# Weighting v with tokens in the partitions instead of channels in the partitions

## The chip, the cores and the metric

The kernel runs on one core of a Trainium2 chip. The metric is the device time of one execution in microseconds (us). The engines are PE (TensorE, matrix products), DVE (VectorE), ACT (ScalarE), POOL (GpSimd) and SP (SyncE, which here only issues DMA copies). Each engine works through its own list of instructions in order and waits on semaphores that the others raise.

## The reference

One AdaLN block over eight batches b of L = 512 tokens and D = 256 channels (16 heads of 16 channels). What matters here is the sparse attention:

```python
q, k, v = h @ Wq.T + bq, h @ Wk.T + bk, h @ Wv.T + bv        # h: modulated layer norm of x
scores = where(mask, einsum('blhd,bmhd->bhlm', q, k), 0.0) / 4
attn = softmax(scores)                                       # mask: m = l and m = l - 1, l - 2, l - 4, ... l - 256
out = einsum('bhlm,bmhd->blhd', attn, v) @ Wo.T + bo
x = x + gate * out                                           # then a second norm and a quantised 256 x 256 layer
```

A masked score is 0, not minus infinity, so each token gives every far token the same small weight ("rest"), and each of the ten near offsets 0, 1, 2, 4 ... 256 a weight of its own. The output is a sum of ten products (weight of an offset, times v shifted by that offset) plus the rest times the sum of v.

## The kernel before, in words

Everything is software-pipelined over the batches: one pass of a loop (a step b) does the softmax and the ten weighted products of batch b, the ten q-times-k products of batch b+1, the first norm of b+3 and b+2, the output projection and second norm of b-1, the quantisation of b-2 and the last layer of b-3. Each engine's list for a step is written out by hand, and so is SP's list of copies. The two functions with most of the elementwise work on DVE are `qk_product` (L1257) and `pv_product` (L1357); each makes ten products of 128 x 1024 elements or less per step.

Before the change q, k and v have channels in the partitions and tokens along the row, so that a shift by an offset is a column offset (`vT[:, :, 0:L-o]`). The weights, however, come out of the softmax with tokens in the partitions. To bring them to the channels, ACT and DVE split them into a high and a low part (L1067, `softmax_low` L1332), PE turns them (`weight_rows`, L739), ACT copies the rows (L1070), and PE multiplies them with a 0/1 matrix so that the 16 channels of a head get the same weight (`broadcast`, L763, 11 per step). Each broadcast lands in one of two PSUM buffers (`ps45`, `ps67` in turn); DVE multiplies it with `vT` into one of four ring buffers, and POOL adds the ring buffers up (`add`, L530). When the last sum of batch b-1 is there, PE projects it (`project`, L783), straight from `pv_buf`; `project(b-1)` stands ahead of `weight_rows(b)` in PE's list.

SP's copies in a step are 5 to 8: the next input batch `x_in` (512 KB), the residual `x_res`, rows and columns of the modulation, biases, and the stored result. ACT reads a new `x_in` in `sums_before(b+3)` (L955), near the start of its list for step b.

Of the kernel before, what the change touches and what calls it, by code (L numbers as in the profile page):

```python
# [13 lines left out]
P = 128  # L14
HEADS = 16
# [11 lines left out]
def adaln_block(nc, x, wq, bq, wk, bk, wv, bv, wo, bo, wf, bf, cond, wmod, out):  # L27
# [19 lines left out]
    REST = NS  # L47
    SLOTS = NS + 1
    TCOL = L // 2
    CHUNKS = SLOTS // 4  # L50

    ORDER = [0, 1, 2, REST] + list(range(3, NO))
    NORD = len(ORDER)
    REST_AT = ORDER.index(REST)
    SETS = [[0, 1, 2, 3], [4, 5, 6, 7], [8, 9]]

    A, BB, RING = 0, 1, 2
    NRING = 4
    MERGE = NO
    ADDS = [1, 2, 3, 4, 5, 6, MERGE, 7, 8, 9]  # L60
    INTO_A = [2, 4, 6, 7, 8, 9, MERGE]
    NADD = len(ADDS)
    LAST_POOL = [2, 3, 4, 5]
# [12 lines left out]
    with ExitStack() as ctx:  # L76
# [11 lines left out]
        sel_bc = sb("sel_bc", [P, 4, NC, P], F32R)  # L88
# [16 lines left out]

        pv_buf = sb("pv_buf", [P, RING + NRING, NC, L])
        wmod_sb = pv_buf[:, 0:3, :, :].rearrange("p a c l -> p (a c l)").rearrange("p (k n) -> p k n", k=NC)
        mod = pv_buf[0:B, 3:5, :, :].rearrange("p a c l -> p (a c l)")[:, 0:MODS * D].rearrange("b (m n) -> b m n", n=D)
# [3 lines left out]
        rows8 = sb("rows8", [B, NROWS, D])  # L112
# [23 lines left out]
        s_sb = sb("s_sb", [P, L])  # L136
        s2_sb = sb("s2_sb", [P, L])
        d = sb("d", [P, NT, NS, HEADS])

        by_t = ps45[:, :, :].rearrange("p k (t c) -> p (k t) c", c=TCOL)  # L140
        w = by_t[:, :, 0:SLOTS * HEADS].rearrange("p t (s h) -> p t s h", h=HEADS)
        mx, em_ps, z_sum = (by_t[:, :, (SLOTS + i) * HEADS:(SLOTS + i + 1) * HEADS] for i in range(3))
# [5 lines left out]
        w_split = sb("w_split", [P, NT, SLOTS, 2, HEADS], F32R)  # L148
        w_rows = sb("w_rows", [P, CHUNKS, L], F32R)

# [3 lines left out]
        x1 = sb("x1", [P, NX1, NT, D])  # L154
        x1_norm = sb("x1_norm", [P, NT, D])
# [7 lines left out]
        xdT = sb("xdT", [P, NC, L])  # L163
# [6 lines left out]
        gated8, rest8 = (xdT[0:B, i, :].rearrange("b (i c) -> b i c", c=D) for i in range(2))  # L170
# [15 lines left out]
        s_selbc = sem("sel_bc_made")  # L186
# [37 lines left out]
        s_hi = sem("weights_high_part")  # L224
        s_lo = sem("weights_split")
        s_wrp = sem("weight_rows_in_psum")
        s_wr = sem("weight_rows_ready")
        s_bc = sem("weights_broadcast")
        s_acc0 = sem("acc_started")
        s_pv = sem("pv_product_done")  # L230
        s_add = sem("pv_pool_added")
        s_addl = sem("pv_last_dve_added")
        s_wog = sem("wo_gated")
# [16 lines left out]
        CONST_BC = CONST_SUM + 3  # L250
        CONST_ALL = CONST_BC + NO
# [8 lines left out]
        TAIL = LAST - 2  # L260
# [13 lines left out]
        def ring(n):  # L274
            return pv_buf[:, RING + (n - 1) % NRING]

        def adds_before(b, n):
            return NADD * b + ADDS.index(n) + 1

        def last_adds(n):  # L280
            return NADD * LAST + LAST_POOL.index(n) + 1
# [15 lines left out]
        def _(sp):  # L297
# [82 lines left out]
            load_cols(2)  # L380
            load_x(3)
# [12 lines left out]
            for b in STEPS:  # L394
                if b < 0:
                    continue
                if has(b - 2) and has(b - 1):
                    load_rows_mod(b - 1)
                if has(b - 3) and has(b - 2):
                    load_row_gb(b - 2)  # L400
                if has(b - 1) and has(b):
                    load_bias_att(b)
                    load_x_res(b)
                if has(b) and has(b + 1):
                    load_row_ga(b + 1)
                if has(b + 3):
                    load_cols(b + 3)
                if has(b + 4):
                    load_x(b + 4)
                if has(b - 3) and has(b - 2):  # L410
                    load_bias_ffn(b - 2)
                if has(b - 3):
                    store(b - 3)
# [18 lines left out]
        def _(pool):  # L432
# [24 lines left out]
            nc.gpsimd.memset(sel_bc_f[:, :, :, :], 0.0).then_inc(s_const, 1)  # L457
            for part in range(2):

                pool.wait_ge(s_const, CONST_SUM + 1 + part)  # L460
                v = sel_bc_f[:, :, :, :].rearrange("p s c (g k) -> p s (c g) k", k=DH)
                nc.gpsimd.affine_select(out=v, in_=v, compare_op=ALU.not_equal, fill=1.0, base=-16 * part,
                                        pattern=[[-32, 4], [-1, HEADS], [0, DH]],
                                        channel_multiplier=1).then_inc(s_const, 1)
            for n in range(1, NO):
                nc.gpsimd.memset(prod[:, n, :, 0:OFFS[n]], 0.0).then_inc(s_const, 1)
            nc.gpsimd.tensor_tensor(fold[:, :], ident[:, 0:P // 2], ident[:, P // 2:P], ALU.add).then_inc(s_const, 1)
# [49 lines left out]
            def add(b, n):  # L517

                i = ADDS.index(n)
                to_a = n in INTO_A  # L520
                o = 0 if n == MERGE else OFFS[n]
                if n != MERGE:
                    pool.wait_ge(s_pv, NO * b + n + 1)
                if to_a:
                    pool.wait_ge(s_acc0, b + 1)
                if i:
                    pool.wait_ge(s_add, NADD * b + i)
                dst = pv_buf[:, A if to_a else BB, :, o:L]
                src = pv_buf[:, BB] if n == MERGE else ring(n)
                nc.gpsimd.tensor_tensor(dst, dst, src[:, :, o:L], ALU.add).then_inc(s_add, 1)  # L530

            def add_last(n):

                pool.wait_ge(s_pv, NO * LAST + n + 1)
                if n == LAST_POOL[0]:
                    pool.wait_ge(s_acc0, LAST + 1)
                else:
                    pool.wait_ge(s_add, last_adds(n) - 1)
                o = OFFS[n]
                dst = pv_buf[:, A, :, o:L]  # L540
                nc.gpsimd.tensor_tensor(dst, dst, ring(n)[:, :, o:L], ALU.add).then_inc(s_add, 1)

            for b in STEPS:
# [6 lines left out]
                if has(b):  # L550
                    gate_projection(b)
                if has(b) and b != LAST:
                    add(b, ADDS[0])
                if has(b + 3):
                    rstd_before(b + 3)
                if has(b) and b != LAST:
                    for n in ADDS[1:3]:
                        add(b, n)
                    if has(b - 1):
                        rstd_after(b - 1)  # L560
                    for n in ADDS[3:]:
                        add(b, n)
            modulate(pool, nc.gpsimd, LAST - 2)
            gate_ffn(LAST - 3)
            gate_projection(LAST)
            add_last(2)
            add_last(3)
# [10 lines left out]
        def _(pe):  # L578
# [17 lines left out]
            def weight_transposes(i):  # L596
# [7 lines left out]
                ps = (ps01, ps67, ps45, ps45, ps23)[i]  # L604
# [49 lines left out]
            def q_rows(b):  # L654
# [5 lines left out]
                else:  # L660
                    pe.wait_ge(s_prod, NO * b)
                for j in range(NC):
# [6 lines left out]
            def v_rows(b, j):  # L669

                if b == 0:
                    pe.wait_ge(s_wTe, 3)
                    pe.wait_ge(s_k, NC)
                else:
                    pe.wait_ge(s_wr, CHUNKS * (b - 1) + (3, 2)[j])
                for k in range(NC):
                    mm = nc.tensor.matmul(ps23[:, j, :], wT[:, 2, k, P * j:P * j + P], hT[:, k, :],  # L677
                                          start=(k == 0), stop=(k == NC - 1))
                mm.then_inc(s_vp, 1)

            def head_sums(b, which):
# [15 lines left out]
                else:  # L697
# [5 lines left out]
                    if b > 3:  # L703
                        pe.wait_ge(s_outb, 2 * (b - 3))
# [8 lines left out]
            def scores_by_token(b):  # L713
# [3 lines left out]
                else:  # L717
                    pe.wait_ge(s_pv, NO * (b - 1) + NO - 1)
# [9 lines left out]
            def weight_rows(b, j):  # L728
                if j == 0:
                    pe.wait_ge(s_lo, b + 1)  # L730
                    if has(b - 3):
                        pe.wait_ge(s_xdT, b - 2)
                    if b == 1:
                        pe.wait_ge(s_wTe, 5)
                if j == 2:
                    pe.wait_ge(s_wr, CHUNKS * b + 1)
                dst = ps23[:, j % 2, :]
                for t in range(NT):
                    mm = nc.tensor.transpose(  # L739
                        dst[:, P * t:P * t + P],  # L740
                        w_split[:, t, 4 * j:4 * j + 4, :, :].bitcast(F32).rearrange("p s a h -> p (s a h)"),
# [745 lines left out]
```

## Time and profile before

| | us |
|---|---|
| median of two runs (421.96 to 425.53) | 423.75 |
| the profiled execution | 425.43 |
| its span, first to last instruction | 423.7 |
| PE busy | 336.9 (80%) |
| DVE busy | 319.9 (75%) |
| POOL busy | 256.4 (61%) |
| ACT busy | 192.5 (45%) |
| mean granted TensorE clock, of full speed | 0.886 |

The engines' lists overlap, so busy shares do not add up. What a step costs is read from the distance between two softmaxes, and what holds a step from the waits inside it. The span is 1.7 us shorter than the time; the rest lies around it.

### The profile page before, as it was taken

The numbers are of one execution on the slowest core, as the hardware profiler recorded it, in microseconds if no ns is written. First come the engines' busy times: TensorE is split into PE (matmuls) and PEld (weight loads), VectorE is DVE, ScalarE is ACT, GpSimd is POOL, SyncE is SP. The second block draws the span as 40 slices with busy tenths as digits, with TensorE's granted clock in tenths as the row PEclk, the third lists the DMA queues.
The fourth block names the chain that finished last, engine by engine and source line by source line (L and its number), as shares of the span: only waits on it lengthen the run. The fifth ranks groups of instructions, "written<-read, shape, count | busy, mean of one in ns | idle before, by whom it ended". The sixth has DMA issues, their size and how long they took to land. (4 is left out here: it accounts for less than half of the span.)

```text
span 423.7 us, 4379 instructions
## 1 busy us (share of the span) xinstructions
PE 336.9 (80%) x1367; PEld 185.6 (44%) x1367; DVE 319.9 (75%) x362; ACT 192.5 (45%) x501; POOL 256.4 (61%) x172
## 2 busy tenths in 40 slices
PE   4599879979976797679977997899777957659466
PEld 1333344446335433454455444544442435337244
DVE  6329769797964997588898889788978786695661
ACT  1468755317741784167356733463345134511220
POOL 8100528924697559945996599559959972880310
PEclk9699989969996999599989998999896959588886
DMA  7701210102010101020303010301030111002211
GB/s 222 204 0 52 70 48 2 50 0 62 3 49 24 63 3 49 9 92 0 101 0 99 2 50 1 101 2 50 0 101 0 51 37 51 1 5 83 57 55 50
DMA packets 20313, 20.09 MB, mean 47 GB/s; under 512 B 3041, under 2 KB 18738, under 8 KB 20290
## 3 DMA queue, kind: packets, MB, share of 16 engines
q1 hardware_dynamic: 20290, 19.81, 14.9%
q8 instruction: 11, 0.18, 0.2%
q14 instruction: 12, 0.10, 0.1%
HBM read 15.53 MB, written 4.27 MB: 47 GB/s over the span
## 5 line engine op out<-in xcount | busy, mean ns | idle before, releaser
L530 POOL TENSOR_TENSOR pv_buf<-pv_buf 128x1022 f32<-128x1022 f32 (+4 forms) x70 | 158.2, 2259 | 43.5 <-DVE pv_buf L1357 35.0
L1357 DVE TENSOR_TENSOR pv_buf<-ps,vT 128x1024 f32<-128x1024 f32 (+4 forms) x80 | 88.4, 1108 | 21.6 <-PE ps L763 15.8
L1257 DVE TENSOR_TENSOR prod<-ps,kT 128x1024 f32<-128x1024 f32 (+4 forms) x80 | 87.3, 1108 | 15.7 <-PE ps L665 15.7
L763 PE MATMUL ps<-w_rows,sel_bc 128*128 128x512 f32 x176 | 75.1, 511 | 20.9 <-DVE pv_buf L1357 17.7
L783 PE MATMUL ps<-wo_g,pv_buf 128*128 128x256 f32 x144 | 49.0, 514 | 13.9 <-POOL pv_buf L530 13.9
L763 PEld LDWEIGHTS ps<-w_rows,sel_bc 128*128 128x128 f32 x176 | 30.6, 199 | 55.8 <-DVE pv_buf L1357 27.4
L783 PEld LDWEIGHTS ps<-wo_g,pv_buf 128*128 128x128 f32 x144 | 37.9, 269 | 26.7 <-issue 18.9
L832 PE MATMUL ps<-wf_g,xdT 128*128 128x256 f32 x128 | 37.5, 444 | 0.0
L1070 ACT ACTIVATE w_rows<-ps 128x512 fp32r<-128x512 f32 x24 | 13.5, 596 | 49.9 <-PE ps L739 49.9
L650 PE MATMUL ps<-hT,wT 128*128 128x512 f32 x64 | 32.4, 637 | 3.7 <-ACT hT L1011 3.7
L694 PE MATMUL ps<-prod,sel_sum 128*32 128x512 f32 x256 | 32.1, 624 | 0.6 <-DVE prod L1257 0.6
L665 PE MATMUL ps<-hT,wT 128*128 128x512 f32 x64 | 31.7, 618 | 0.0
L513 POOL TENSOR_TENSOR rstd<-var,minus_half 128x4 f32<-128x4 f32 x8 | 9.1, 1132 | 36.5 <-ACT var L995 21.7
L1263 DVE TENSOR_TENSOR x<-ps,x_res 128x1024 f32<-128x1024 f32 x8 | 9.8, 1225 | 27.6 <-PE ps L783 27.6
L832 PEld LDWEIGHTS ps<-wf_g,xdT 128*128 128x128 f32 x128 | 26.7, 220 | 8.2 <-issue 4.5
L677 PE MATMUL ps<-hT,wT 128*128 128x512 f32 x64 | 30.2, 597 | 0.0
L1295 DVE TENSOR_TENSOR outb<-ps,x 128x512 f32<-128x512 f32 x16 | 10.9, 687 | 22.0 <-PE ps L832 22.0
L506 POOL TENSOR_TENSOR rstd<-var,minus_half 128x4 f32<-128x4 f32 x8 | 8.3, 1033 | 30.5 <-ACT var L968 27.5
L947 ACT ACTIVATE x_norm<-x,shift,rstd 128x256 f32<-128x256 f32 x32 | 16.5, 587 | 17.1 <-POOL shift L515 17.1
L1055 ACT ACTIVATE q<-zq,tie 128x1024 fp8e4<-128x1024 f32 x8 | 9.2, 1148 | 32.5 <-DVE zq L1279 19.3
L489 POOL TENSOR_TENSOR wo_g<-wT,row_ga 128x512 f32<-128x512 f32 x8 | 10.2, 1276 | 21.9 <-PE ps L783 17.4
L807 PE MATMUL ps<-ident,zq 128*128 128x128 f32 x64 | 9.7, 299 | 15.9 <-DVE zq L1285 15.9
(141 smaller groups left out, 561.0 us busy)
## 6 DMA issues: line engine op xcount, KB each, us to landing
x_in<-in_L_attn_x SPq DMA_DIRECT2D x8, 512.0 KB, 3.6
x_res<-in_L_attn_x SPq DMA_DIRECT2D x8, 512.0 KB, 3.9
out_x<-outb SPq DMA_DIRECT2D x7, 512.0 KB, 3.0
rows_mod<-mod_rows SPq DMA_DIRECT2D x8, 256.0 KB, 3.1
pv_buf<-in_L_wmod SPq DMA_DIRECT2D x1, 1024.0 KB, 8.0
row_ga<-mod_rows SPq DMA_DIRECT2D x8, 128.0 KB, 3.6
row_gb<-mod_rows SPq DMA_DIRECT2D x8, 128.0 KB, 3.2
pv_buf<-in_L_wmod SPq DMA_DIRECT2D x1, 512.0 KB, 4.4
```

Source lines behind the costliest of these rows:

```text
L530: nc.gpsimd.tensor_tensor(dst, dst, src[:, :, o:L], ALU.add).then_inc(s_add, 1)
L650: mm = nc.tensor.matmul(ps23[:, j, :], wT[:, 1, k, P * j:P * j + P], hT[:, k, :], start=(k == 0), stop=(k == NC - 1))
L665: mm = nc.tensor.matmul(ps01[:, j, :], wT[:, 0, k, P * j:P * j + P], hT[:, k, :], start=False, stop=(k == NC - 1))
L677: mm = nc.tensor.matmul(ps23[:, j, :], wT[:, 2, k, P * j:P * j + P], hT[:, k, :], start=(k == 0), stop=(k == NC - 1))
L694: mm = nc.tensor.matmul(ps23[32 * g:32 * g + 32, 1, :], sel_sum[:, which, c, :], prod[:, n, c, :], start=(c == 0 and which == 0), stop=(c ...
L763: mm = nc.tensor.matmul(ps[:, c, :], sel_bc[:, s % 4, c, :], w_rows[:, s // 4, :], start=True, stop=True)
L783: mm = nc.tensor.matmul(ps67[:, k2, col:col + D], pv_buf[:, part, k, P * t:P * t + P], wo_g[:, k, :], start=False, stop=last and t % 2 == ...
L832: mm = nc.tensor.matmul(ps23[:, bank, col:col + D], xdT[:, k, P * t:P * t + P], wf_g[:, k, :], start=False, stop=(t % 2 == 1 and k == NC - 1))
L947: ins = nc.scalar.activation(dst[:, t, :], src[:, t, :], ACT.Identity, scale=rstd[:, t:t + 1], bias=shift[:, t:t + 1])
L1070: nc.scalar.activation(w_rows[:, j, :], ps23[:, j % 2, :], ACT.Copy).then_inc(s_wr, 1)
L1257: nc.vector.tensor_tensor(prod[:, n, :, o:L], ps01[:, :, o:L], kT[:, b % 2, :, 0:L - o], ALU.mult).then_inc(s_prod, 1)
L1357: nc.vector.tensor_tensor(dst[:, :, o:L], ps[:, :, o:L], vT[:, b % 2, :, 0:L - o], ALU.mult).then_inc(s_pv, 1)
```

## The change

The products with v are made with tokens in the partitions, where the weights already are. So the split, the turning and the broadcasts of the weights go, with their PSUM traffic. In their place:

- DVE reads the weights where the softmax left them (`w` in `ps45`), with stride zero over the 16 channels of a head (`pv_product`).
- v is produced with tokens in the partitions (`v_rows`). A shift by 128 or 256 tokens is a shift by whole tiles of the row. A shift by 1 to 64 tokens moves data between partitions, and is made by DMA: for each of these seven offsets o, two copies per batch (`shift_v`), one of 128 - o partitions of 4,096 bytes and one of o partitions of 3,072 bytes, from `v_base` to `v_shift`. All are issued by SP, among the others. There is one buffer for each offset, so a copy for batch b waits until the product of that offset in batch b-1 is done.
- The rest term is folded away: h is centred over the tokens (`centre_h` on ACT), so v has no mean, and the mean comes back as a bias (`v_means`, `evacuate_attention`).
- The sum is turned back to channels by eight PE transposes (`attention_transposes`) and copied by ACT before `project`.
- POOL adds nine products instead of ten, the last layer uses other PSUM banks (`ps67`), and several lists are in another order.

```diff
+            def shift_v(b, n):
+                i, o = SHIFTED.index(n), OFFS[n]
+                sp.wait_ge(s_v, NC * (b + 1))
+                if b > 0:
+                    sp.wait_ge(s_pv, NO * (b - 1) + n + 1)
+                sp.dma_start(v_shift[o:P, i, :, :], v_base[0:P - o, b % 2, :, :]).then_inc(s_shift[i][0], 16)
+                sp.dma_start(v_shift[0:o, i, 1:NT, :], v_base[P - o:P, b % 2, 0:NT - 1, :]).then_inc(s_shift[i][1], 16)
...
-            def v_rows(b, j):
+            def v_rows(b):
+                pe.wait_ge(s_hcen, b + 1)
...
+                            mm = nc.tensor.matmul(ps23[:, k2, col:col + D], h_cen[:, k, P * t:P * t + P],
+                                                  wT[:, 2, k, :], start=(t % 2 == 0 and k == 0),
...
+            def attention_transposes(b):
+                pe.wait_ge(s_vm, b + 1)
...
+                    pe.wait_ge(s_add, NADD * (b + 1))
...
-            def weight_rows(b, j):
-                if j == 0:
-                    pe.wait_ge(s_lo, b + 1)
...
-            def broadcast(b, k):
...
-                    mm = nc.tensor.matmul(ps[:, c, :], sel_bc[:, s % 4, c, :], w_rows[:, s // 4, :],
-                                          start=True, stop=True)
...
+            def centre_h(b):
+                act.wait_ge(s_hT, NC * (b + 1))
...
+                for c in range(NC):
+                    ins = nc.scalar.activation(h_cen[:, c, :], hT[:, c, :], ACT.Identity, bias=h_off[:, c:c + 1])
...
             def evacuate_v(b):
                 if b > 1:
                     act.wait_ge(s_pv, NO * (b - 1))
-                    act.wait_ge(s_acc0, b - 1)
...
-            def softmax_low(b):
-                dve.wait_ge(s_hi, b + 1)
...
             def pv_product(b, n):
...
+                if n in SHIFTED:
+                    i = SHIFTED.index(n)
...
+                    dve.wait_ge(s_shift[i][0], 16 * b + 16)
+                    dve.wait_ge(s_shift[i][1], 16 * b + 16)
+                    v_n = v_shift[:, i, :, :]
+                else:
+                    v_n = v_base[:, b % 2, 0:NT - t, :]
+                weights = w[:, t:NT, SLOT[n], :].unsqueeze(3).broadcast_to([P, NT - t, HEADS, DH])
...
                 if main:
-                    high_part_and_rows(b)
+                    evacuate_v(b + 1)
                 if norm1:
                     squares_before(b + 3)
-                if main:
-                    evacuate_v(b + 1)
-                    start_acc(b)
+                if has(b - 1):
+                    evacuate_attention(b - 1)
```

SP's list for one full step, in the middle of the program, reads before:

```order
L339 DMA rows_mod<-mod_rows 128x512
L344 DMA row_gb<-mod_rows 128x256
L354 DMA bias_att<-gated_biases 3x256
L363 DMA x_res<-in_L_attn_x 128x4x256
L349 DMA row_ga<-mod_rows 128x256
```

and now, for the same place (the sizes are partitions by elements of 4 bytes; the copies into `v_shift` are those of batch b+1):

```order
L358 DMA v_shift<-v_base 127x1024
L359 DMA v_shift<-v_base 1x16x48
L358 DMA v_shift<-v_base 126x1024
L359 DMA v_shift<-v_base 2x768
L322 DMA cols<-mod_cols 128x4
L358 DMA v_shift<-v_base 124x1024
L359 DMA v_shift<-v_base 4x768
L342 DMA bias_att<-gated_biases 3x256
L351 DMA x_res<-in_L_attn_x 128x4x256
L358 DMA v_shift<-v_base 120x1024
L359 DMA v_shift<-v_base 8x768
L337 DMA row_ga<-mod_rows 128x256
```

In the rest of that list the copies of 112 and 96 partitions follow, then `x_in` of the next batch, then the copy of 64. So the input batch moved behind six of the seven shifted copies.

ACT's list for a full step now begins so (q is the quantised row, em and score_buf belong to the softmax of batch b, x_in is batch b+3, v_base is batch b+1):

```order
L1007 ACTIVATE q<-zq,tie 128x1024
L1012 ACTIVATE em<-mx 128x64
L1014 ACTIVATE ps<-score_buf 128x4x176
L888 ACTIVATE dump,sum<-x_in 128x256 x4
L999 ACTIVATE w_raw<-ps 128x512 x2
L974 ACTIVATE v_base<-ps 128x512 x2
```

The sums over `x_in` (L888) stand ahead of the copy of v out of PSUM (L974), on which all of `shift_v` waits; before the change they stood ahead of it too, with the weight rows between them.

## Rows read from the trace of the kernel before

**Rows 1.** Busy time of each engine in stretches: four steps and the end.

```profile
core 0: us, PE busy (x) PEld busy (x) DVE busy (x) ACT busy (x) POOL busy (x), PEclk, DMA share, GB/s
211.60:253.00 41.40, 36.25 (x162) 20.57 (x162) 35.10 (x39) 24.16 (x66) 31.75 (x18) 0.96 0.12 39
295.00:339.00 44.00, 36.10 (x151) 19.17 (x150) 37.22 (x39) 15.81 (x40) 37.12 (x20) 0.88 0.11 37
339.00:393.00 54.00, 37.54 (x130) 25.45 (x130) 39.41 (x40) 16.55 (x38) 28.44 (x14) 0.75 0.11 35
393.00:423.70 30.70, 18.00 (x61) 11.92 (x60) 15.60 (x26) 5.27 (x9) 4.62 (x4) 0.76 0.18 56
```

**Rows 2.** Line L1305, the first instruction of each softmax: durations, first and last start.

```profile
L1305 DVE TENSOR_REDUCE ps<-ps x8: 886/887/900, 46.1 to 339.2; 128x64 f32<-128x704 f32 x8
```

**Rows 3.** Timeline of a step: start, duration, engine, line, operation [idle before].

```profile
216.71 1.26 POOL L530 TENSOR_TENSOR pv_buf<-pv_buf 128x512 f32<-128x512 f32 x1 [0.17 <-POOL pv_buf L530]
...
218.12 5.18 PE L783 MATMUL ps<-wo_g,pv_buf 128*128 128x256 f32 x16 [1.58 <-POOL pv_buf L530]
...
223.13 1.04 PE L739 MATMUL ps<-ident,w_split 128*128 128x128 f32 x8
...
224.51 0.71 PE L763 MATMUL ps<-w_rows,sel_bc 128*128 128x512 f32 x2 [0.34 <-ACT w_rows L1070]
...
225.26 1.22 DVE L1357 TENSOR_TENSOR pv_buf<-ps,vT 128x1024 f32<-128x1024 f32 x1 [0.70 <-PE ps L763]
...
227.53 1.21 DVE L1357 TENSOR_TENSOR pv_buf<-ps,vT 128x1022 f32<-128x1022 f32 x1
...
228.82 2.36 POOL L530 TENSOR_TENSOR pv_buf<-pv_buf 128x1022 f32<-128x1022 f32 x1 [3.62 <-DVE pv_buf L1357]
```

**Rows 4.** Groups by line and shape: busy us, mean ns of one, idle before.

```profile
L763 PE MATMUL ps<-w_rows,sel_bc 128*128 128x512 f32 x176 | 75.1, 511 | 20.9 <-DVE pv_buf L1357 17.7 <-ACT w_rows L1070 2.7 <-ACT pv_buf L1046 0.4
...
L1295 DVE TENSOR_TENSOR outb<-ps,x 128x512 f32<-128x512 f32 x16 | 10.9, 687 | 22.0 <-PE ps L832 22.0
...
L1357 DVE TENSOR_TENSOR pv_buf<-ps,vT 128x1024 f32<-128x1024 f32 x8 | 9.8, 1225 | 6.5 <-PE ps L763 6.5
...
L1332 DVE TENSOR_TENSOR w_split<-ps,w_split 128x768 fp32r<-128x768 f32 x8 | 7.6, 949 | 0.9 <-ACT w_split L1067 0.9
```

**Rows 5.** Groups by line and shape of ACT's work around the copy of v.

```profile
L955 ACT ACTIVATE dump<-x_in 128x256 f32<-128x256 f32 x28 | 11.2, 401 | 0.4 <-DMA x_in<-in_L_attn_x 0.4
...
L1037 ACT ACTIVATE xdT<-ps 128x512 f32<-128x512 f32 x16 | 8.6, 591 | 18.7 <-PE ps L807 18.7
```

**Rows 6.** DMA queues, and copies with size and median us from issue to landing.

```profile
DMA packets 20313, 20.09 MB, mean 47 GB/s; under 512 B 3041, under 2 KB 18738, under 8 KB 20290
...
x_in<-in_L_attn_x SPq DMA_DIRECT2D x8, 512.0 KB, 3.6
...
bias_att<-gated_biases SPq DMA_DIRECT2D x8, 1.5 KB
...
cols<-mod_cols SPq DMA_DIRECT2D x7, 2.0 KB, 1.6
```

**Rows 7.** The stretch in which the rows of 4,096 bytes of `wmod` are loaded.

```profile
9.00:11.00 2.00, 1.94 (x10) 0.86 (x8) 1.90 (x5) 0.00 (x0) 0.98 (x3) 1.00 1.07 398
```

**Rows 8.** SP's timeline at the program's start: start, duration, copy.

```profile
38.89 0.34 SPq L334 DMA_DIRECT2D cols<-mod_cols  x1
...
50.84 0.33 SPq L349 DMA_DIRECT2D row_ga<-mod_rows  x1
...
54.86 0.27 SPq L359 DMA_DIRECT2D bias_ffn<-gated_biases  x1
```

**Rows 9.** Timeline: the last copy of v in one step, the softmax after it.

```profile
230.07 0.69 ACT L1027 ACTIVATE vT<-ps,bias_cols 128x512 f32<-128x512 f32 x1 [0.67 <-PE ps L677]
...
254.15 0.89 DVE L1305 TENSOR_REDUCE ps<-ps 128x64 f32<-128x704 f32 x1
```

**Rows 10.** DVE's timeline of the last batch: its wait for the projection of batch 6.

```profile
352.49 1.22 DVE L1263 TENSOR_TENSOR x<-ps,x_res 128x1024 f32<-128x1024 f32 x1 [3.20 <-PE ps L783]
```

More of the change, by code:

```diff
@@ L46, in adaln_block @@
     NS = 11
-    REST = NS
-    SLOTS = NS + 1
     TCOL = L // 2
[L50 to L54, printed above, removed]
     SETS = [[0, 1, 2, 3], [4, 5, 6, 7], [8, 9]]
[L57 to L63, printed above, removed]
+    SHIFTED = [n for n in range(NO) if 0 < OFFS[n] < P]
+    RING, NRING = 2, 4
+    NADD = NO - 1
+    LAST_POOL = [3, 4, 5]
     LAST_DVE = [1, 6, 7, 8, 9]
@@ L169, in adaln_block @@
         sgn, mag = outb[0:B, 0:2, :], outb[0:B, 2:4, :]
-        gated8, rest8 = (xdT[0:B, i, :].rearrange("b (i c) -> b i c", c=D) for i in range(2))
+        gated8, rest8 = h2[0:B, 0:2, :], h2[0:B, 2:4, :]
         s_cond = sem("condition_loaded")
@@ L211, in adaln_block @@
         s_k = sem("k_ready")
+        s_hoff = sem("h_mean_ready")
+        s_hcen = sem("centred_h_ready")
         s_vp = sem("v_in_psum")
         s_v = sem("v_ready")
+        s_shift = [[sem(f"v_{part}_shifted_by_{OFFS[n]}") for part in ("inside_tile", "across_tiles")] for n in SHIFTED]
         s_prod = sem("qk_products_ready")
@@ L380, in _ @@
             load_cols(2)
+            for n in SHIFTED:
+                shift_v(0, n)
             load_x(3)
@@ L392, in _ @@
             load_bias_ffn(0)
[L394 to L397, printed above, removed]
+            for b in range(LAST):
+                if has(b - 2):
                     load_rows_mod(b - 1)
-                if has(b - 3) and has(b - 2):
+                if has(b - 3):
                     load_row_gb(b - 2)
-                if has(b - 1) and has(b):
+                shift_v(b + 1, 1)
+                shift_v(b + 1, 2)
+                if has(b + 3):
+                    load_cols(b + 3)
+                shift_v(b + 1, 3)
+                if has(b - 1):
                     load_bias_att(b)
                     load_x_res(b)
[L404 to L407, printed above, removed]
+                shift_v(b + 1, 4)
+                load_row_ga(b + 1)
+                shift_v(b + 1, 5)
+                shift_v(b + 1, 6)
+                if has(b - 3):
+                    load_bias_ffn(b - 2)
                 if has(b + 4):
                     load_x(b + 4)
-                if has(b - 3) and has(b - 2):
-                    load_bias_ffn(b - 2)
+                shift_v(b + 1, 7)
                 if has(b - 3):
@@ L456, in _ @@
             assert n == CONST_SUM
[L457 to L464, printed above, removed]
             for n in range(1, NO):
                 nc.gpsimd.memset(prod[:, n, :, 0:OFFS[n]], 0.0).then_inc(s_const, 1)
+            for i, n in enumerate(SHIFTED):
+                nc.gpsimd.memset(v_shift[0:OFFS[n], i, 0, :], 0.0).then_inc(s_const, 1)
             nc.gpsimd.tensor_tensor(fold[:, :], ident[:, 0:P // 2], ident[:, P // 2:P], ALU.add).then_inc(s_const, 1)
@@ L550, in _ @@
                 if has(b):
-                    gate_projection(b)
-                if has(b) and b != LAST:
-                    add(b, ADDS[0])
+                    add(b, 1)
+                    add(b, 2)
                 if has(b + 3):
                     rstd_before(b + 3)
[L556 to L562, printed above, removed]
+                if has(b):
+                    add(b, 3)
+                    gate_projection(b)
+                    add(b, 4)
+                    add(b, 5)
+                    add(b, 6)
+                if has(b - 1):
+                    rstd_after(b - 1)
+                if has(b):
+                    add(b, 7)
+                    add(b, 8)
+                    add(b, 9)
             modulate(pool, nc.gpsimd, LAST - 2)
             gate_ffn(LAST - 3)
+            add_last(3)
             gate_projection(LAST)
-            add_last(2)
-            add_last(3)
             rstd_after(LAST - 1)
@@ L717, in scores_by_token @@
                 else:
-                    pe.wait_ge(s_pv, NO * (b - 1) + NO - 1)
+                    pe.wait_ge(s_d, b)
+                if b == 2:
+                    pe.wait_ge(s_wTe, 5)
+                if has(b - 2):
+                    pe.wait_ge(s_x1, b - 1)
+                if has(b - 4):
+                    pe.wait_ge(s_outb, 2 * (b - 3))
                 for t in range(NT):
@@ L776, in project_bias @@
                                      bias_att[:, :].unsqueeze(1).broadcast_to([NSPLIT, 2, D]), start=True, stop=False)
-            def project_part(part, last):
+                pe.wait_ge(s_wog, b + 1)
                 for t in range(NT):
@@ L782, in project_part @@
                     for k in range(NC):
[L783 to L793 removed]
+                        mm = nc.tensor.matmul(ps67[:, k2, col:col + D], attnT[:, k, P * t:P * t + P],
+                                              wo_g[:, k, :], start=False, stop=(t % 2 == 1 and k == NC - 1))
+                mm.then_inc(s_yp, 1)
             def xd_transposes(b):
@@ L877, in _ @@
                     weight_transposes(3)
-                if main:
-                    broadcast(b, 7)
+                if b == 1:
+                    weight_transposes(4)
                 if pre:
@@ L902, in _ @@
             xd_transposes(LAST - 3)
+            v_means(LAST - 1)
+            attention_transposes(LAST - 1)
             project(LAST - 1)
-            weight_rows(LAST, 0)
-            weight_rows(LAST, 1)
-            broadcast(LAST, 0)
-            weight_rows(LAST, 2)
-            for k in range(1, 8):
-                broadcast(LAST, k)
             ffn(LAST - 3, 0)
-            broadcast(LAST, 8)
             ffn(LAST - 3, 1)
-            broadcast(LAST, 9)
-            broadcast(LAST, 10)
+            v_means(LAST)
             xd_transposes(LAST - 2)
-            project_bias(LAST)
-            pe.wait_ge(s_wog, B)
-            pe.wait_ge(s_add, last_adds(LAST_POOL[-1]))
-            project_part(A, False)
             ffn(LAST - 2, 0)
-            pe.wait_ge(s_addl, len(LAST_DVE))
-            project_part(BB, True)
             ffn(LAST - 2, 1)
+            attention_transposes(LAST)
+            project(LAST)
             xd_transposes(LAST - 1)
@@ L1010, in h_modulated @@
                     mod_cols = cols
+                if has(b - 4):
+                    act.wait_ge(s_vmp, b - 3)
                 nc.scalar.activation(hT[:, c, :], ps23[:, c, :], ACT.Identity, scale=mod_cols[:, NC + c:NC + c + 1],
-                                     bias=mod_cols[:, c:c + 1]).then_inc(s_hT, 1)
+                                     bias=mod_cols[:, c:c + 1],
+                                     accum_out=h_sum[:, b % 4, c:c + 1]).then_inc(s_hT, 1)
+            def centre_h(b):
+                act.wait_ge(s_hT, NC * (b + 1))
+                if b > 0:
+                    act.wait_ge(s_vp, NC * b)
+                    act.wait_ge(s_hcen, b)
+                nc.scalar.activation(h_off[:, :], h_sum[:, b % 4, :], ACT.Copy, scale=-1.0 / L).then_inc(s_hoff, 1)
+                act.wait_ge(s_hoff, b + 1)
+                for c in range(NC):
+                    ins = nc.scalar.activation(h_cen[:, c, :], hT[:, c, :], ACT.Identity, bias=h_off[:, c:c + 1])
+                ins.then_inc(s_hcen, 1)
             def evacuate_k(b, j):
@@ L1079, in _ @@
             evacuate_k(0, 0)
-            act.wait_ge(s_const, CONST_BC)
-            nc.scalar.activation(sel_bc[:, :, :, :], sel_bc_f[:, :, :, :], ACT.Copy).then_inc(s_selbc, 1)
+            centre_h(0)
             sums_before(1)
@@ L1087, in _ @@
             h_modulated(1, 0)
+            centre_h(1)
             sums_before(2)
@@ L1116, in _ @@
                     h_modulated(b + 2, 0)
+                    evacuate_k(b + 2, 1)
+                    evacuate_k(b + 2, 0)
+                    centre_h(b + 2)
                 if has(b - 1):
                     sums_after(b - 1)
-                if ahead:
-                    evacuate_k(b + 2, 1)
-                    evacuate_k(b + 2, 0)
+                if b == 1:
+                    evacuate_weight(4)
                 if has(b - 1):
@@ L1136, in _ @@
                     norm_before(2)
+                if has(b - 1):
+                    norm_after(b - 1)
             quantised(LAST - 3)
@@ L1403, in _ @@
                 qk(4)
+                if has(b - 1):
+                    residual(b - 1)
                 pv(4)
```

392 lines of the change are left out of this document (161 added, 231 removed).

## The prediction, made before the change was run

> **What bounds the kernel now.** First the distance between softmaxes [rows 2]: seven steps lie between 46.1 and 339.2, so one step costs 293.1/7 = 41.9 us, and the end behind the last softmax 423.7 - 339.2 = 84.5. Then the table by stretches [rows 1]: in a full step of 41.4 us no engine is full; DVE works 35.1, PE 36.25, POOL 31.75. DVE is the nearest to a bound and still idles 6.3. The timeline of a step [rows 3] shows what takes that time, a loop: POOL's last add of batch b-1, PE's `project`, which waited 1.58 us for it and holds PE for 5.18, then `weight_rows`, the row copies, the first broadcast, DVE's first and second product, and only then POOL's first add of batch b, after 3.62 us of idle. The other waits of DVE are those for the broadcasts and 2.75 us per step for the last layer (22.0/8) [rows 4].
>
> **What is removed.** Eleven broadcasts per step, 75.1/8 = 9.4 us of PE [rows 4], with the eight transposes of the weights and ACT's split; 0.95 us of DVE (`softmax_low`); one of POOL's ten adds; and the loop itself, as no broadcast stands behind `project` any more.
>
> **What is added on the engines.** A v product is still one DVE instruction that reads PSUM. Its lower bound is no change (1.225 us [rows 4]). The upper bound is double. The nearest row with a strided read of PSUM is the softmax's reduce, 704 elements in 0.887 us [rows 2], 1.26 ns per element against 1.20 for the product: stride costs next to nothing there, so I take nothing. The seven products of offsets 1 to 64 become full width, 2 x 127 elements more, 0.3 us. DVE per step: 35.1 - 0.95 + 0.3 = 34.4. On PE the new `v_rows` has about the columns of the old; eight transposes cost about what the eight of `weight_rows` did; PE falls to some 27 of a step and bounds nothing. ACT gains `centre_h` and the copy of the turned sum, three to four instructions of 0.59 us [rows 5]; it works 24 of 41 us [rows 1], so these are hidden except where ACT stands in a chain, below.
>
> **The copies.** Fourteen more DMAs per step on SP's queue move 7 x 128 rows of 4,096 bytes less 127 x 1,024 bytes, 3.54 MB a step. DMA has a share of 0.12 now [rows 1]. Spread over 16 engines the copies would take 8.9 us of a step at 398 GB/s [rows 7], and would be hidden. So the question is how they are spread. The count of small packets answers it [rows 6]: of 3,041, 1,920 are the 16-byte pieces of `cols` (7 x 128) and of the whole column table (1,024). The remaining 1,121 are 64 x 16 + 97. The program has 64 copies of 128 partitions, and 26 of 1, 2, 3 or 8 partitions, whose partitions add up to 97. That is one small packet for each engine that a copy uses, with 16 engines for 128 partitions, 8 for 8, 3 for 3 (`bias_att`). An even deal fits all of it: the engines get equal numbers of partitions. Then 112, 96 and 64 partitions give 16 engines 7, 6 and 4 rows each, 120 give 15 engines 8, 126 give 14 engines 9, 124 give 4 engines 31, and 127, which is prime, gives one engine all 127. (The Trainium skill, "DMA: Bandwidth & Descriptors", in the section on why a DMA increments its semaphore by 16, states it so, with 127 partitions on one engine; no copy of before has 127.)
>
> The engine that takes part in all of them gets 127 + 9 + 31 + 8 + 7 + 6 + 4 = 192 rows of 4,096 bytes per batch, and the rest waits behind. What does a row cost? In the stretch in which rows of the same size are loaded, all 16 engines are busy at 398 GB/s [rows 7]: 24.9 GB/s each, 165 ns a row. The upper bound is from `x_in`: 512 KB in 3.6 us, less the 1.6 that the 2 KB copy takes anyway [rows 6], is 16.4 GB/s an engine, 250 ns for 4,096 bytes. The lower is that the copies cost the step nothing (rival A). I take 165, from rows of the same size. (The same page's specification of some 27 GiB/s per engine would make it an estimated 141 ns, and the sum below some 401 us; the trace's 165 decides.)
>
> **The new loop.** `x_in` stands behind the copies of 127, 126, 124, 120, 112 and 96 partitions in SP's list, and ACT's sums over `x_in` stand ahead of its copy of v for the next batch, which starts the next 127. So as long as inputs are loaded a step cannot be shorter than:
> - on that engine 188 rows x 0.165 = 31.0; six rows of 3,072 bytes, 0.7; `x_res` and `x_in`, 1.5 each (between 32 KB at 24.9 GB/s = 1.3 and 3.6 - 1.6 = 2.0); `row_ga` 0.3: 35.0
> - from the last byte to the landing 1.6 [rows 6]
> - ACT: four sums of 0.4 = 1.6, two copies of 0.59 = 1.2, v's two 1.2 [rows 5], waits between 0.3
>
> Together 40.9, say 41 us, against 41.9 before. DVE (34.4) and POOL lie beneath. What was a loop over PE and POOL has become one over a single DMA engine, nearly as long.
>
> **The sum.** (1) The first v: the columns are issued at 38.89 [rows 8], `centre_h` adds 1.4: 40.3. (2) The first 192 rows, 31.7, with 1.2 of small rows, 1.5 of `x_in` and 1.6 to land: `x_in` of batch 3 at 76.3. (3) Behind it the modulation rows queue up, which now take 4.0 from `row_ga` to `bias_ffn` (50.84 to 54.86) [rows 8], so the copy of v of batch 1 is done at 80.5. (4) Four more loops of 41: v of batch 5 at 244.5. (5) From v's copy to the softmax of that batch 24.1 before (230.07 to 254.15) [rows 9]; there is no `project` of 5.2 ahead now, but the q-k products come later behind the products that wait for copies: bounds 23 and 31, I take 28, softmax 5 at 272.5. (6) Two steps without an input, bound by DVE: between 34.4 and 34.4 + 2.75, I take 35.5; softmax 7 at 343.5, 4.3 later than before. (7) The end, 84.5: DVE's wait of 3.2 for the projection [rows 10] and `softmax_low` fall away, the last sum's turn comes back; bounds 0 and -8, I take -4.5. Span 343.5 + 80 = 423.5, time 425.2 with the 1.7 around it, against 425.4 of the profiled execution. That execution lies 1.7 above the median of 423.75; so **424 us**, no difference to speak of.
>
> The path holds 192 + 4 x 188 = 944 rows, so each 10 ns of a row moves the time by 9.4 us, or 2.2%.
>
> **The rivals.**
> - A, the copies are hidden (they spread over the engines after all, in shares like 8, 8 ... 7, which the count of packets would allow too). Then the steps are 35.5 from the first: 46.1 + 7 x 35.5 + 80 + 1.7 = 376 us. For it: their 8.9 us fit four times into a step. Against it: the 97 also fits, more simply, the even deal. Chance 0.13.
> - B, one engine, but its rows are cheaper, as 15 others are idle then and the source is not HBM: 155 ns and less give 415 and less; 145 gives 405. Below 138 the loop is under 36 and A's time is approached. Nothing of before shows an engine alone. Chance 0.24.
> - C, slower: one engine, rows dearer. From 174 ns on the time is over 2% up: 944 x 0.009 = 8.5. At 185 it is 443; at the bound of 250, 504. For it: `x_in`'s 250; a copy from SBUF to SBUF takes its bytes from and to the same partitions' side; and any wait between one copy and the next counts seven times a step. Against: the rows in question are of 4,096 bytes, not 1,024. Chance 0.22.
> - D, slower: the strided read doubles the product, 9 to 10 x 1.2 = 11 us more DVE a step, 45: 46.1 + 7 x 45 + 82 = 443. Against: the reduce's 0.887. Chance 0.04.
> - The clock alone: granted 0.96 in a busy step and 0.75 in the end [rows 1], where PE works 37.5 of 54 us. With longer waits it may fall earlier; PE has 14 us of slack per step now, so this moves only the end, by 1 to 3 us, and is no case of its own.
>
> **How the numbers follow.** My own case, 415 to 432, has 0.37: rows of 156 to 173 ns. A and B are faster by over 2% (0.37), C and D slower (0.26); 2% is about what a measurement of this kernel can tell from no change. The range leaves out A's 0.13 and about 0.07 above: down to B's 150 ns less some 10 for bounds (5) and (7), 398; up to C's 186 ns, 444. The likeliest case's own range is 415 to 432.
>
> **What would show it.** The 127-partition copy landing some 22 us after its issue and the 112 one, were it alone, in about 3; `x_in` landing 35 us behind the first shift instead of 3.6; ACT idle before its sums (L888), ended by `x_in`; softmaxes 41 us apart up to batch 5 and about 35.5 behind; DVE idle before the products of small offsets, ended by `v_shift`; the products themselves at about 1.2 us; the mean DMA share low in spite of it. Landings of about 3 us for the 127 copy would prove A, and steps of 45 with DVE busy throughout D. If step times agree but a chain ends in POOL or PE, the step named "the new loop" is wrong though the total may be right.

## The result, and the profile after

| | us | ratio to before |
|---|---|---|
| before, median of 10 runs (420.83 to 426.63) | 424.93 | 1 |
| changed kernel, median of 11 runs (439.33 to 443.78) | 442.11 | 1.0418 [1.0378, 1.0457] |
| profiled execution of the changed kernel, its span | 440.89, 439.2 | |

The ratios, here and below, are those of the mean times over the fast runs. The change made the kernel 4.2% slower, although it takes work off every compute engine. Its page shows that first: PE is busy 292.7 us where it was 336.9, DVE 310.3 instead of 319.9, POOL 241.1 instead of 256.4, in a longer span.

```profile
span 439.2 us, 4268 instructions
...
PE 292.7 (67%) x1271; PEld 175.9 (40%) x1271; DVE 310.3 (71%) x347; ACT 182.9 (42%) x500; POOL 241.1 (55%) x168
...
DMA packets 28881, 48.40 MB, mean 110 GB/s; under 512 B 4449, under 2 KB 20146, under 8 KB 28858
```

So waiting has grown. The summed waits of the changed kernel name it: ACT stood 84.6 us, in five waits, before its sums over `x_in`. Before the change that line waited 0.4 us [rows 5].

```profile
ACT dump L888 <- DMA x_in<-in_L_attn_x: 84.6, 5, 28.3
...
DVE pv_buf L1303 <- DMA v_shift<-v_base: 15.0, 4, 8.6
```

One turn of the loop, in the SP and ACT timelines: v of batch 2 is copied until 123.90, the copy of 127 partitions is issued at 123.93, `x_in` of batch 5 at 153.81, and ACT's sums can start at 165.22, 41.3 us after the first shift. So 29.9 us of the 41.3 pass before `x_in` is issued at all, while SP works through its list with issues as long as 7.88 us, and 11.4 behind its issue. The copy of v for batch 3 follows at once.

```profile
122.85 1.05 ACT L974 ACTIVATE v_base<-ps 128x512 f32<-128x512 f32 x2
```

```profile
123.93 0.70 SPq L358 DMA_DIRECT2D v_shift<-v_base  x1
124.67 7.88 SPq L359 DMA_DIRECT2D v_shift<-v_base  x1
...
153.81 0.62 SPq L318 DMA_DIRECT2D x_in<-in_L_attn_x  x1
```

```profile
165.22 0.42 ACT L888 ACTIVATE dump<-x_in 128x256 f32<-128x256 f32 x1 [11.65 <-DMA x_in<-in_L_attn_x]
...
166.83 1.06 ACT L974 ACTIVATE v_base<-ps 128x512 f32<-128x512 f32 x2
```

The stretches from softmax to softmax answer to [rows 1]: four with inputs still loading, two without, and the end. Columns: length, then PE, PEld (PE's weight loads), DVE, ACT and POOL busy, the granted clock, the DMA share (mean busy share of the 16 DMA engines), GB/s.

```profile
97.18:150.68 53.50, 28.04 (x133) 17.64 (x132) 30.75 (x35) 21.30 (x64) 24.94 (x15) 0.78 0.39 112
150.68:195.24 44.56, 31.94 (x129) 18.02 (x128) 33.25 (x34) 20.67 (x63) 27.05 (x16) 0.76 0.41 118
195.24:238.54 43.30, 33.15 (x156) 20.62 (x156) 35.71 (x36) 23.32 (x67) 30.88 (x18) 0.88 0.37 109
238.54:283.46 44.92, 32.60 (x155) 20.47 (x156) 35.81 (x37) 23.09 (x67) 31.00 (x18) 0.85 0.42 126
283.46:319.49 36.03, 31.77 (x158) 18.64 (x158) 35.72 (x37) 17.61 (x45) 29.72 (x16) 1.00 0.43 128
319.49:355.51 36.02, 27.49 (x134) 17.04 (x133) 35.71 (x38) 13.37 (x35) 29.72 (x16) 0.91 0.42 126
355.51:439.20 83.69, 49.57 (x172) 35.60 (x172) 53.09 (x64) 21.07 (x48) 34.81 (x18) 0.69 0.28 84
```

As soon as no `x_in` is loaded, a step takes 36.03 us and DVE is busy for 35.72 of it. With `x_in` it takes 43 to 45, and 53.5 at first, where the longer start works through. What the copies cost per row can be read from short stretches of the same turn: 127 to 133 us, where the copy of 127 partitions runs alone, from 134 on, where the copies issued behind it run on other engines, 137 to 145, where some four engines are busy, and 162 to 165, up to the landing of `x_in`, where only one still works.

```profile
127.00:133.00 6.00, 6.00 (x27) 4.80 (x26) 0.00 (x0) 2.79 (x6) 2.93 (x3) 0.68 0.06 26
134.00:137.00 3.00, 3.00 (x10) 1.71 (x9) 2.15 (x2) 0.43 (x1) 1.27 (x1) 1.00 0.59 171
137.00:142.00 5.00, 3.54 (x23) 1.11 (x21) 5.00 (x6) 3.94 (x14) 4.57 (x2) 1.00 0.27 80
142.00:145.00 3.00, 2.31 (x24) 0.67 (x24) 3.00 (x4) 2.94 (x13) 2.58 (x2) 1.00 0.24 92
146.00:152.00 6.00, 4.07 (x14) 3.13 (x15) 1.93 (x5) 3.97 (x9) 5.63 (x6) 0.66 0.82 230
154.00:157.00 3.00, 3.00 (x8) 1.00 (x7) 2.86 (x5) 0.00 (x0) 2.65 (x2) 0.87 0.90 220
162.00:165.00 3.00, 0.00 (x0) 0.00 (x0) 3.00 (x3) 0.00 (x0) 2.84 (x2) 1.00 0.07 25
```

A share of 0.06 is one engine of 16; it moves 26 GB/s, which is 4,096/26 = 157 ns a row. A share of 0.82 is 13.1 engines; 230/13.1 = 17.5 GB/s each, or 234 ns for 4,096 bytes; at 0.90 it is 268. Loads of `x_res` and `x_in` in rows of 1,024 bytes run in these two stretches as well, so they are no pure price of a shifted row; one without such loads, from the first experiment, is below (225 ns). At 0.27 the same working gives 221 ns, at 0.24 it gives 171: rows are dearer at times with only four engines at work.

### The profile page after: what moved, and what is told of

The parts are those of the page before. It is cut to its first block and busy times, and to the rows that moved or that the text cites. A ratio compares the mean times of both kernels' runs of the same rounds, so it can differ in the third digit from the quotient of the medians.

```text
span 439.2 us, 4268 instructions
## 1 busy us (share of the span) xinstructions
PE 292.7 (67%) x1271; PEld 175.9 (40%) x1271; DVE 310.3 (71%) x347; ACT 182.9 (42%) x500; POOL 241.1 (55%) x168
## 2 busy tenths in 40 slices
DMA packets 28881, 48.40 MB, mean 110 GB/s; under 512 B 4449, under 2 KB 20146, under 8 KB 28858
## 5 line engine op out<-in xcount | busy, mean ns | idle before, releaser
L520 POOL TENSOR_TENSOR pv_buf<-pv_buf 128x1024 f32<-128x1024 f32 (+2 forms) x63 | 141.5, 2246 | 61.2 <-DVE pv_buf L1303 56.0
L1303 DVE TENSOR_TENSOR pv_buf<-v_shift,ps 128x1024 f32<-128x1024 f32 x56 | 67.9, 1212 | 21.4 <-DMA v_shift<-v_base 15.0
L888 ACT ACTIVATE dump<-x_in 128x256 f32<-128x256 f32 x28 | 11.3, 403 | 84.6 <-DMA x_in<-in_L_attn_x 84.6
L803 PE MATMUL ps<-wf_g,w_raw 128*128 128x256 f32 x128 | 37.7, 445 | 2.2 <-POOL wf_g L494 2.2
L768 PE MATMUL ps<-wo_g,w_raw 128*128 128x256 f32 x128 | 38.7, 469 | 0.0
L702 PE MATMUL ps<-ident,pv_buf 128*128 128x128 f32 x64 | 13.1, 371 | 35.3 <-ACT v_mean L982 35.3
L641 PE MATMUL ps<-hT,wT 128*128 128x512 f32 x64 | 33.2, 668 | 3.8 <-ACT hT L946 3.8
L768 PEld LDWEIGHTS ps<-wo_g,w_raw 128*128 128x128 f32 x128 | 30.0, 240 | 10.7 <-issue 5.2
L657 PE MATMUL ps<-hT,wT 128*128 128x512 f32 x64 | 33.5, 648 | 0.0
L803 PEld LDWEIGHTS ps<-wf_g,w_raw 128*128 128x128 f32 x128 | 26.8, 220 | 10.6 <-issue 4.1
L674 PE MATMUL ps<-wT,h_cen 128*128 128x256 f32 x128 | 29.0, 380 | 0.0
L966 ACT ACTIVATE kT<-ps,bias_cols 128x512 f32<-128x512 f32 x16 | 11.0, 687 | 41.3 <-PE ps L641 41.3
L1303 DVE TENSOR_TENSOR pv_buf<-v_base,ps 128x1024 f32<-128x1024 f32 (+2 forms) x24 | 22.3, 950 | 5.8 <-POOL pv_buf L520 3.9
L674 PEld LDWEIGHTS ps<-wT,h_cen 128*128 128x128 f32 x128 | 23.9, 190 | 5.2 <-issue 2.3
## 6 DMA issues: line engine op xcount, KB each, us to landing
x_in<-in_L_attn_x SPq DMA_DIRECT2D x8, 512.0 KB, 11.3
x_res<-in_L_attn_x SPq DMA_DIRECT2D x8, 512.0 KB, 14.9
```

Source lines behind the costliest of these rows:

```text
L520: nc.gpsimd.tensor_tensor(dst, dst, ring(b, n)[:, t:NT, :], ALU.add).then_inc(s_add, 1)
L641: mm = nc.tensor.matmul(ps23[:, j, :], wT[:, 1, k, P * j:P * j + P], hT[:, k, :], start=(k == 0), stop=(k == NC - 1))
L657: mm = nc.tensor.matmul(ps01[:, j, :], wT[:, 0, k, P * j:P * j + P], hT[:, k, :], start=False, stop=(k == NC - 1))
L674: mm = nc.tensor.matmul(ps23[:, k2, col:col + D], h_cen[:, k, P * t:P * t + P], wT[:, 2, k, :], start=(t % 2 == 0 and k == 0), stop=(t % 2 ...
L702: mm = nc.tensor.transpose(ps67[:, c, P * t:P * t + P], pv_buf[:, b % 2, t, P * c:P * c + P], ident[:, :])
L768: mm = nc.tensor.matmul(ps67[:, k2, col:col + D], attnT[:, k, P * t:P * t + P], wo_g[:, k, :], start=False, stop=(t % 2 == 1 and k == NC - 1))
```

## The experiments

Theory: the rows that pile up on one DMA engine hold back `x_in`, and ACT's order makes a loop of it. Rivals: the volume of the copies, issuing on SP's queue, the stride-zero read, or the rest of the change.

**Spreading the three uneven copies.**

```diff
-sp.dma_start(v_shift[o:P, i, :, :], v_base[0:P - o, b % 2, :, :]).then_inc(s_shift[i][0], 16)
+first = 112 if o < 8 else P - o
+sp.dma_start(v_shift[o:o + first, i, :, :], v_base[0:first, b % 2, :, :]).then_inc(s_shift[i][0], 16)
+if first < P - o:
+    sp.dma_start(v_shift[o + first:P, i, :, :], v_base[first:P - o, b % 2, :, :]).then_inc(s_shift2[i], 16)
```

> The copies of 127, 126 and 124 partitions are each made as two: 112 partitions, which the even deal gives to 16 engines with 7 rows each, and the rest of 15, 14 or 12, one row per engine. Bytes are unchanged, three copies more per step. Theory (one DMA engine's queue is the loop): that engine has 49 rows a step instead of 192, x_in lands within some 10 us, no wait of ACT for x_in is left, steps fall from 44 to the 36 that the last two steps show, and the time is 43.5 + 7 x 36 + 84 + 2 = 382 us (375 to 395). Rival (what costs is the volume of 3.5 MB a step between partitions, whatever engine carries it): steps stay above 42, 430 to 445 us. Rival (issuing on SP's queue costs): three more copies make it slower than 442.

Measured: 372.44 us, ratio to before 0.8754 [0.8711, 0.8796]. That is 70 us less than the changed kernel, with the same bytes and three copies more per step: neither the volume nor the number of copies to issue was the cost. It is also below the expected 375 to 395. The first softmax starts at 43.2 and the last at 290.7, so a step is 35.4 on average and not 36, and the end behind it takes 81.2 and not 84. In a late step DVE is busy 35.70 of 36.01 us. ACT still waits 8.9 us for `x_in`, in two waits at the start, where none were expected. Its median landings, against 11.3 and 14.9 us for `x_in` and `x_res` in the changed kernel:

```profile
x_in<-in_L_attn_x SPq DMA_DIRECT2D x8, 512.0 KB, 5.3
x_res<-in_L_attn_x SPq DMA_DIRECT2D x8, 512.0 KB, 3.6
```

```profile
218.72:254.73 36.01, 30.31 (x155) 18.11 (x154) 35.70 (x38) 17.58 (x44) 29.72 (x16) 1.00 0.52 143
```

From 235 to 237 us only shifted copies run in it: 0.85 x 16 = 13.6 engines at 247/13.6 = 18.2 GB/s each, or 225 ns a row, where one engine alone needs 157.

```profile
235.00:237.00 2.00, 2.00 (x8) 1.20 (x7) 1.97 (x3) 0.00 (x0) 1.07 (x1) 1.00 0.85 247
```

This version beats both kernels.

**No copies at all.** `shift_v` issues nothing and the products of offsets 1 to 64 read `v_base`.

> All fourteen copies into v_shift are left out; the products of offsets 1 to 64 read v_base unshifted, at the same size. So everything else of the change is timed by itself. Theory (the copies are all that makes it slower): steps of 35 to 37, time 375 to 385, and products at 1.2 us. Rival (reading weights from PSUM with stride zero, or the turned sum before the projection, costs the step): over 400 us.

Measured: 372.21 us, in a single run, below the expected 375 to 385. The copies are all that made the change slower, and spread over the engines they cost nothing that this run can show (372.44 against 372.21). Without them the end, from the last softmax (290.9) to the end of the span (370.5), is 79.6 us. The stride-zero read costs nothing either: in the changed kernel the product takes 1212 ns, before 1225 [rows 4].

```profile
L1303 DVE TENSOR_TENSOR pv_buf<-v_shift,ps 128x1024 f32<-128x1024 f32 x56 | 67.9, 1212 | 21.4 <-DMA v_shift<-v_base 15.0 <-POOL pv_buf L520 6.2
```

**28 rows fewer on the engine.** As the first, but

```diff
-first = 112 if o < 8 else P - o
+first = 97 if o == 1 else P - o
```

> Only the copy of 127 partitions is cut, into 97 (a prime: one engine by the even deal) and 30 (15 engines, two rows each). The lowest engine gets 28 rows less of about 130. Theory (the loop is that engine's rows, 0.159 us each): 28 x 0.159 = 4.5 us less per loop, five such loops, 442 - 22 = 420 us (415 to 426), the steps still bound by x_in's landing at 39 to 40 us. Rival (one engine is not the bound, or another wait would take over at once): 436 to 444. Rival (the cost is the mere existence of a copy on one engine, not its rows): 380 to 442, no telling by rows.

Measured: 421.13 us, 0.9951 [0.991, 0.9993] of before, 21.0 less than the changed kernel where 22 were expected. So rows count, not the mere presence of an uneven copy. Where the time was saved differs from the expectation: v's copies are (241.63 - 76.48)/4 = 41.3 apart, against (256.74 - 78.66)/4 = 44.5 in the changed kernel, 3.2 less and not 4.5, and no run shows why; another 3 us came from the end (80.7 us behind the last softmax instead of 83.7), where no product of the last batch waits for a copy any more.

**The engine alone.** From batch 1 on the lowest engine gets its rows and the others next to nothing.

```diff
-sp.dma_start(v_shift[o:P, i, :, :], v_base[0:P - o, b % 2, :, :]).then_inc(s_shift[i][0], 16)
+rows = {1: 127, 2: 17, 4: 31, 8: 0, 16: 17, 32: 0, 64: 0}[o] if b else P - o
+...  # dma_start of that many partitions, or of 64 bytes
```

> From batch 1 on the lowest engine gets the same 4,096-byte rows as in the changed kernel, but the other engines get almost none: 127 partitions (one engine), 31 instead of 124, 17 and 17 instead of 126, 120, 112, 96 and 64; by the even deal a prime above 16 lies on one engine. The copies of offsets 8, 32 and 64 shrink to 64 bytes. So the number of copies is the same, bytes are missing, and the products read partly stale data. Theory (rows alone cost 0.159 us, and the 5.8 us by which the engine's 40 us exceed 34.2 come from the other engines' copies running at the same time): distance of v's copies 44.4 - 5.8 = 38.6 in four loops, 442 - 23 = 419 us (412 to 426). Rival (the excess is a cost per copy, or idle gaps of the engine): distance stays at 44, 438 to 444.

Measured: 429.95 us, 12.2 less than the changed kernel, between the theory's 412 to 426 and the rival's 438 to 444. v's copies are (246.65 - 80.47)/4 = 41.5 us apart, 3.0 less than in the changed kernel, where 5.8 were expected, although 192 rows lie ahead of `x_in` here and 188 there. So the other engines' copies at the same time cost the loop some 3 us, and not all that I had put down to them. What is left, 41.5, is close to what the prediction worked out for the loop (41). A stretch of this run in which that engine is almost alone, to be set beside the two above:

```profile
127.00:133.00 6.00, 6.00 (x28) 4.93 (x27) 0.00 (x0) 2.79 (x6) 2.36 (x2) 0.79 0.06 27
138.00:144.00 6.00, 3.85 (x40) 0.93 (x32) 6.00 (x7) 5.90 (x24) 5.50 (x3) 1.00 0.07 29
```

**Only the 127 cut.** As the first, with `112 if o == 1 else P - o`; 126 and 124 partitions stay on 14 and 4 engines.

> Only the copy of 127 partitions is cut, into 112 and 15; 126 and 124 stay on 14 and 4 engines. The lowest engine keeps 8 + 9 + 31 + 8 + 7 + 6 + 4 = 73 rows a step, some 12 to 16 us. Theory (its rows matter only until they fit under DVE's step of 36): as with all three cut, 370 to 377 us. Rival (each uneven copy costs): half way, 385 to 415.

Measured: 385.42 us, 0.9103 [0.9041, 0.9166]: above the theory's 377 and at the lower edge of the rival's range. The steady steps are indeed 36 us, but the first batches are not: ACT still waits 29.3 us for `x_in`, in four waits, and the softmax of batch 4 starts at 194.6 instead of 182.7. My reading is that the inputs are wanted sooner than every 36 us at the start, and that the rows still unevenly spread make them late there; which of the two uneven copies does it was not tested.

```profile
ACT dump L892 <- DMA x_in<-in_L_attn_x: 29.3, 4, 11.5
```

**Breaking the loop in ACT's list.**

```diff
-if norm1:
-    sums_before(b + 3)
 if has(b - 3):
     evacuate_xd(b - 3)
 if main:
     evacuate_v(b + 1)
+if norm1:
+    sums_before(b + 3)
```

> ACT's sums over x_in stand behind its copy of v instead of ahead of it; all copies as in the changed kernel. So v of the next batch no longer waits for x_in, which stands behind six shifted copies. Theory (loop through x_in, with one engine's 39 to 40 us of packets a step as the bound beneath it): steps fall from 44.4 to about 40, time 422 us (415 to 430). Rival (the loop through ACT is the whole cost): steps of 36, 385 to 400. Rival (ACT's order does not matter because products wait for the copies anyway and the engine was never idle): 438 to 444.

Measured: 430.39 us, 1.0128 [1.0073, 1.0182]; expected were 422 (415 to 430). The first loop fell away, v of batch 1 is copied by 58.2 instead of 79.7. But from there to batch 5 (244.4) it is 46.5 us a step and not 40: 8 of the 21 us are lost again. ACT still stood 46.1 us for `x_in`, now behind its copy of v and ahead of the rest of its list. The order of ACT's list is not the main cause, as changing it gave back 12 us of 70; it sets which work waits for `x_in`.

**`x_in` from ACT's queue.**

```diff
-                if has(b + 4):
-                    load_x(b + 4)          # SP's list
+                if b >= 0 and has(b + 4):  # end of ACT's step
+                    act.wait_ge(s_xnorm, b + 4)
+                    act.dma_start(x_in[:, :, :], x[b + 4].rearrange("(t p) d -> p t d", p=P)).then_inc(s_xin, 16)
```

> The loads of x_in for batches 4 to 7 are issued from ACT's queue, at the end of ACT's step, instead of from SP's, behind six shifted copies; copies unchanged. Theory (a queue of its own lets x_in pass the rows that wait on the engine; the engine's 34 to 40 us per step then remain as the bound): ACT's wait for x_in shrinks below 20 us in all, steps of 36 to 40, 400 to 425 us. Rival (the engine takes all rows in order of issue, whichever queue they come from): 436 to 444, x_in landing 20 us and more after its issue.

Measured: 429.68 us, 1.0123 [1.0086, 1.0159], above the theory's 425 and below the rival's 436. From batch 1 to 5 v's copies are (230.42 - 79.22)/4 = 37.8 apart, as expected. But ACT's wait for `x_in` fell to 53.3 us and not below 20; 29.0 of it is the first wait, for an `x_in` that SP still issues. That `x_in` passed the rows is not shown either: it landed 11.4 us after its issue (median), as late as in the changed kernel (11.3). It was issued earlier, 20.7 us behind the first shift of batch 2 (112.53 to 133.24) instead of 29.9. The time came back as other waits: DVE for `v_shift`, and PE's weight loads 25.0 us for a bias row, and the end took 425.5 - 337.9 = 87.6. SP fell behind as well: v of batch 3 was copied by 147.5, and its first shift was issued at 154.18.

```profile
ACT dump L886 <- DMA x_in<-in_L_attn_x: 53.3, 5, 29.0
...
DVE pv_buf L1304 <- DMA v_shift<-v_base: 26.4, 9, 8.9
PEld ps L760 <- DMA bias_att<-gated_biases: 25.0, 5, 9.7
```

## Why the prediction was right or wrong

The time, 442.1, lies inside the range (398 to 444) and near its upper edge; the likeliest case, no difference, did not come, and slower had only 0.26. The mechanism was found, one of its terms was too small.

- **The deal: right.** Small packets rose from 3,041 to 4,449, by 1,408. The even deal gives, per batch, 1 + 14 + 4 + 15 + 16 + 16 + 16 = 82 engines for the seven large copies and 16 + 2 + 4 + 8 + 16 + 16 + 16 = 78 for the small ones (the single partition goes as 16 pieces of 192 bytes): 8 x 160 = 1,280, and 8 x 16 = 128 pieces. 1,280 + 128 = 1,408, exactly. The rule of the Trainium skill ("DMA: Bandwidth & Descriptors", on why a DMA increments its semaphore by 16) agrees: the copy of 127 runs at a share of 0.06, one engine.
- **The price of a row alone: right, within 5%.** 157 ns in the trace, 165 taken from [rows 7]. The some 27 GiB/s of the Trainium skill ("DMA: Bandwidth & Descriptors", "Specifications"), an estimated 141 ns, were too fast here.
- **The new loop: mis-sized.** Four loops took 44.5 each, not 41: 14.1 us of the 15.7 by which the span was missed (439.2 for 423.5). The failed term is "188 rows x 0.165 = 31.0": it took a row at one price, whatever else runs. A row costs 157 ns alone and 225 with 13.6 engines at work on shifted copies, and from 10 us behind the first shift (134 us, share 0.59) the engine's rows run beside those of others. Without the others' copies the loop is 41.5, so 3 us of the missing 3.5 come from them; that they come by way of dearer rows is read from the stretches and was not tested apart. Put in the terms of rival C, as if the whole miss lay in the path's 944 rows, it is (442 - 424)/944 = 19 ns a row. C's argument was another (bytes between the same partitions); that copies slow each other was not among its reasons.
- **Steps (1) to (3): two errors that cancelled, by luck.** The columns were issued at 34.11 and not at 38.89, and v of batch 0 was copied by 32.5, not 40.3. Then ACT could read `x_in` 42.6 us after the first shift (34.49 to 77.05), where step (2) has 36.0. So v of batch 1 came at 79.7 for 80.5 (step (3)'s own sum, 76.3 + 4.0, is 80.3).
- **Step (5):** 25.7 for 28 (257.8 to 283.46). **Step (6):** 36.0 for 35.5; DVE's busy 35.7 a step was taken as 34.4, so the bound was named rightly and there was less idle time on top.
- **Step (7), the end:** 83.7 for 80. The missing 3.7 match DVE's two waits for `v_shift` of the last batch, 2.92 and 0.71:

```profile
369.92 1.22 DVE L1303 TENSOR_TENSOR pv_buf<-v_shift,ps 128x1024 f32<-128x1024 f32 x1 [2.92 <-DMA v_shift<-v_base]
...
372.99 1.22 DVE L1303 TENSOR_TENSOR pv_buf<-v_shift,ps 128x1024 f32<-128x1024 f32 x1 [0.71 <-DMA v_shift<-v_base]
```

  Where these waits are gone the end is shorter: 80.7 with 28 rows fewer, 81.2 with the copies spread, 79.6 without copies. The sum closes: -0.8 (v of batch 1) + 14.1 - 2.3 + 1.0 + 3.7 = 15.7.
- **Rival A, copies hidden: not so here,** but its price was near: 376 worked out, 372.4 with the copies spread. So the change without its uneven copies is worth 52 us, and that was more than paid away on one DMA engine. How much of the 52 is the loop of [rows 3] no run separates.
- **B** fell: rows of 157 ns were cheaper than taken, yet only for as long as the engine was alone. **D** fell: 1212 ns.

What the copies contend for, when a row costs 225 ns instead of 157, stays open: the stretches show it with 13.6 engines at work, and at times with four, but not where.

## What to carry to other kernels

Before a transfer goes into a loop, work out how many rows its busiest DMA engine gets, not its bytes: a mean share of 0.4 hid an engine behind whose rows `x_in` landed 41 us into a loop of 44.5, and cutting the copies of 127, 126 and 124 partitions into 112 and a rest each turned a loss of 4% into a gain of 12.5%; cutting that of 127 alone made it 9%. Look for what stands behind such a copy in the same queue and who waits for that; moving the waiter (ACT's order, another queue) gave back a sixth of what spreading the rows gave. Rows of concurrent copies should be priced from a stretch in which as many engines work.

## What was not expected of the hardware

- Rows of 4,096 bytes copied from one partition to another cost more when several engines copy: 157 ns on one engine alone, 225 ns with a share of 0.85. With four engines at work it was 221 ns in one stretch and 171 in the next.
- SP itself stood still behind a copy whose rows all lie on one engine: issuing the 3 KB copy behind the 127 partitions took 7.88 us (above), and one in the last batches took 13.38. With the copies spread, the two issues behind the first copy, of its rest of 15 partitions and of the 3 KB, took 0.87 and 0.79.

```profile
332.99 13.38 SPq L359 DMA_DIRECT2D v_shift<-v_base  x1
```

```profile
122.33 0.87 SPq L362 DMA_DIRECT2D v_shift<-v_base  x1
123.24 0.79 SPq L363 DMA_DIRECT2D v_shift<-v_base  x1
```
